# Reordering the handover from the last image's attention to the text rows in a fused embed, attention and mixture-of-experts kernel

**Profile.** How to read it: one execution, slowest core, us unless ns; L and a number is a source line. 1 busy time by engine, 2 the same in 40 slices (tenths; PEclk the granted TensorE clock), 3 DMA queues, 4 the chain that set the end, 5 groups by cost and what they waited for, 6 DMA issues and landing times.

```text
span 711.5 us, 17836 instructions
## 1 busy us (share of the span) xinstructions
PE 604.2 (85%) x6944; PEld 496.3 (70%) x6945; DVE 346.5 (49%) x698; ACT 279.9 (39%) x703; POOL 266.4 (37%) x320
## 2 busy tenths in 40 slices
PE   6689999999998878962199999999999999999700
PEld 3456677676676655541189999999999999999600
DVE  4466887887887745445822232323232332323155
ACT  2557747667445242430023333332424233333223
POOL 5100101001021013431137676555555564546347
PEclk9879999999999985595589999999999999999955
DMA  7665764856211541068122222221222222222153
GB/s 249 205 238 159 239 217 153 271 171 220 78 47 39 231 169 71 2 234 337 18 82 38 37 35 39 33 41 30 38 36 37 37 37 37 37 37 35 17 148 125
DMA packets 36663, 76.52 MB, mean 108 GB/s; under 512 B 6176, under 2 KB 24800, under 8 KB 34432
## 3 DMA queue, kind: packets, MB, share of 16 engines
q1 hardware_dynamic: 26880, 64.17, 26.5%
q0 software_dynamic: 9728, 11.56, 10.4%
HBM read 62.98 MB, written 12.73 MB: 106 GB/s over the span
## 4 chain that ended last, share of the span: by engine, by line
PE 66%; DVE 10%; ACT 7%; issue 6%; DMA 3%; POOL 3%; POOLq 3%; DVEq 2%; ACTq 0%
PE quad L726 22%; PE bank L737 20%; DVE work L1141 3%; ACT region L976 3%; PE bank L1519 2%; DMA region<-table 2%; PE bank L1397 2%; PE bank L1497 2%; PE quad L1470 2%; DVE part L1079 1%; PE quad L1433 1%; PE bank L715 1%; PE quad L1407 1%; PE bank L1635 1%; PE quad L1437 1%
## 5 line engine op out<-in xcount | busy, mean ns | idle before, releaser
L726 PEld LDWEIGHTS quad<-work,scratch 128*128 128x128 f32 x1376 | 161.9, 194 | 3.7 <-ACT work L471 1.6
L726 PE MATMUL quad<-work,scratch 128*128 128x128 f32 x1376 | 162.5, 277 | 1.0 <-ACT work L471 1.0
L737 PE MATMUL bank<-region,work 128*128 x688 | 155.5, 380 | 0.0
L737 PEld LDWEIGHTS bank<-region,work 128*128 128x128 f32 x688 | 127.7, 191 | 15.4
L419 POOL DMA_INDIRECT sum_rows<-work x43 | 85.6, 1992 | 112.1 <-DVE work L652 109.1
L649 DVE TENSOR_TENSOR work<-bank,work 128x256 f32<-128x256 f32 x43 | 18.3, 425 | 179.1 <-PE bank L737 179.1
L471 ACT ACTIVATE work<-bank 128x256 f32<-128x256 f32 x43 | 16.5, 383 | 224.3 <-PE bank L715 224.3
L479 ACT ACTIVATE work<-quad,scratch 128x128 f32<-128x128 f32 x344 | 93.1, 390 | 4.6 <-PE quad L726 4.6
L1141 DVE TENSOR_REDUCE work<-quad 128x4 f32<-128x1024 f32 (+1 forms) x48 | 56.5, 1220 | 22.1 <-PE quad L1433 15.9
L944 ACT ACTIVATE region<-region 128x1000 f32<-128x1000 f32 x52 | 53.7, 1039 | 15.3 <-DMA region<-table 15.0
L976 ACT ACTIVATE region<-quad 128x1024 f32<-128x1024 f32 x48 | 46.7, 1028 | 32.7 <-PE quad L1470 31.2
(11 more groups left out here) (218 smaller groups left out, 800.5 us busy)
## 6 DMA issues: line engine op xcount, KB each, us to landing
region<-table SPq DMA_DIRECT2D x64, 500.0 KB, 4.6
region<-w SPq DMA_DIRECT2D x16, 1024.0 KB, 8.4
region<-sum_rows SPq DMA_DIRECT2D x9, 256.0 KB, 4.9
work<-x_patches SPq DMA_DIRECT2D x8, 256.0 KB, 5.1
n_rows<-region SPq DMA_DIRECT2D x8, 256.0 KB, 4.3
sum_rows<-region SPq DMA_DIRECT2D x8, 256.0 KB, 5.2
out<-region SPq DMA_DIRECT2D x8, 256.0 KB, 2.3
work<-b SPq DMA_DIRECT2D x1, 1024.0 KB, 6.0
```

The source lines that it names most:

```text
L726: last = nc.tensor.matmul(hid[par][c // 4][:, c % 4 * P:c % 4 * P + P], w1_cur[:, par, k, c * P:c * P + P], xg_t[:, k, :], start=(k == 0), ...
L737: last = nc.tensor.matmul(y_ps[par][:, 0:D], h_t[:, par, c, :], w2_sb[:, e, c, :], start=(c == 0), stop=(c == FC - 1))
```

**Timings so far.**

| what | value |
|---|---|
| median of 3 runs | 711.78 us |
| profiled execution, its own time | 713.58 us |
| profiled execution, span | 711.5 us |
| mean granted TensorE clock | 0.912 |
| PE busy | 604.2 us (85%) |
| DVE busy | 346.5 us (49%) |
| ACT busy | 279.9 us (39%) |
| POOL busy | 266.4 us (37%) |

**Task.**

```python
h = _L0_tok_ref(x, L0_tok_W, L0_tok_gamma)
h = jnp.concatenate([h, _L0_txt_ref(x_txt, L0_txt_weight)], axis=1)
h = h + _L0_attn_ref(_layernorm(h, axis=-1), ...)   # softmax((q k^T) * scale, causal) v, W_O
h = h + _L0_ffn_ref(_layernorm(h, axis=-1), ...)    # router, top 2 of 8 experts, layer norm inside
```

**Patch.** On VectorE, the maxima of the first text rows and the first reciprocal (`text_sums(0, 0)`) stand between the last image's contexts; its last context follows `text_sums(0, 1)`, and the logits of the image before stand behind the second maxima of b = 1. On TensorE, the first text scores stand ahead of the last image's `weigh(B - 1, 1, 1)`; the transposes for the router stand behind `text_scores(1, 0)` and the router's product behind `text_scores(1, 1)`. The wait for the logits moves from the first half of `text_turn(0, ...)` to the second.

```diff
--- before.py
+++ after.py
@@ -1302,25 +1302,28 @@
                 last.then_inc(s_tcx, 1)
 
             context(B - 1, 0, 0)
+            text_maxima(0, 0)
             context(B - 1, 0, 1)
-            for b in range(B + 2):
+            text_maxima(0, 1)
+            text_sums(0, 0)
+            context(B - 1, 1, 0)
+            for b in range(1, B + 2):
                 if b < B:
                     text_maxima(b, 0)
-                if 0 < b <= B:
+                if b <= B:
                     text_sums(b - 1, 1)
+                    if b == 1:
+                        context(B - 1, 1, 1)
                     text_turned_out(b - 1, 0)
                 if b < B:
                     text_maxima(b, 1)
-                if b == 0:
-                    router_logits(B - 2)
-                    context(B - 1, 1, 0)
-                    context(B - 1, 1, 1)
-                if b < B:
+                    if b == 1:
+                        router_logits(B - 2)
                     text_sums(b, 0)
+                if b <= B and b % 2:
+                    text_turned_out(b - 1, 1)
                 if b == 1:
                     after_attention(B - 1)
-                if 0 < b <= B and b % 2:
-                    text_turned_out(b - 1, 1)
                 if b == 2:
                     after_norm(B - 1, n2)
                 if b % TG == 1 and b > 1:
@@ -1623,10 +1626,11 @@
                 pe.wait_ge(s_tP, 2 * b + half + 1)
                 if b:
                     pe.wait_ge(s_tte[half], b)
-                elif half == 0:
+                else:
 
                     pe.wait_ge(s_cx, 4 * (B - 1) + 2)
-                    pe.wait_ge(s_lge, B - 1)
+                    if half:
+                        pe.wait_ge(s_lge, B - 1)
                 if b and b % TG == 0 and half == 1:
                     pe.wait_ge(s_ttx, b // TG)
                 for i in range(2):
@@ -1672,22 +1676,24 @@
                                                     skip_group_check=True)
                 last.then_inc(s_tpx, 1)
 
+            text_scores(0, 0)
             weigh(B - 1, 1, 1)
-            text_scores(0, 0)
             text_scores(0, 1)
             weigh_later(B - 1, 0)
             weigh_later(B - 1, 1)
-            norm2_turned(B - 2)
-            router(B - 2)
             for b in range(1, B + 2):
                 if b < B:
                     text_scores(b, 0)
+                if b == 1:
+                    norm2_turned(B - 2)
                 if b >= 2:
                     text_weigh(b - 2)
                 if b <= B:
                     text_turn(b - 1, 0)
                 if b < B:
                     text_scores(b, 1)
+                if b == 1:
+                    router(B - 2)
                 if b <= B:
                     text_turn(b - 1, 1)
                 if b == 1:
```

**Forecast.** The bound was the chain of waits between TensorE, VectorE, ScalarE and GpSimd through the handover. Projection start 3.5 us earlier plus about 1.3 us shorter projection gave 4.8 us: 711.8 - 4.8 = 707.0 us, range 702.0 to 711.8.

**After the run.** Change in run time: -0.68%.

The changed kernel took 703.65 us (median of 20 runs, 701.35 to 710.56) where the kernel before took 711.75 us (median of 20, 702.67 to 713.91). The ratio is 0.9932, with a 95% interval of 0.9902 to 0.9961: 4.8 us less, between 2.8 and 7.0 us. The medians lie further apart (8.1 us) than the ratio says, because the ratio compares mean times without the three highest runs of before, which lie over 1.5% above its fastest; with them the means are 5.5 us apart. Both kernels scatter by over 9 us (11.2 and 9.2 us), and the scatter goes with TensorE's mean granted clock: the changed kernel's slowest runs (708.16, 708.36 and 710.56 us) had 0.916, 0.917 and 0.912, its other 17 had 0.923 to 0.935.

The account below looks back on a forecast made before the run.

Parts of the forecast that it names:

- The size: Whole kernel: 4.8 us of gain reaches the end, 711.8 - 4.8 = 707.0 us.
- The case that was called likeliest, within 1%: Whole kernel: the time stays within 1% of before, chance 0.70; faster by over 1% had 0.22, slower 0.08.
- The start of the text rows: Handover: first text reciprocal moves from 264.3 to about 258.5 us, first transposes on TensorE from 265.85 to about 261.
- The projection: Output projection after image attention: starts at about 265.7 us instead of 269.18, 3.5 us gained, and runs about 1.3 us shorter.
- What carried it: Handover: GpSimd idled 14.35 us until the first text reciprocal, which VectorE reached only after the logits and two late contexts.
- The maxima: Text maxima on VectorE, behind the projection: begin near 270.2 us instead of 275.03.
- the text loop taken as unchanged: Text loop behind the handover: it and the routing stay unchanged, so the 4.8 us reach the end.
- The rival: Text rows: denser start loses full-clock stretches, TensorE's 23.49 us busy grow roughly 7 us, 714 us; slower by over 1%: 0.08.

**Why the prediction was right.**

The main cause of the measured gain of 4.8 us is the order of the handover between the last image's attention and the text rows. It is worth 3.6 to 4.3 us. With TensorE's clock held at full speed in both orders, by extra transposes in TensorE's waits (fillers), the old order took 703.09 us and the new one 698.79 us, and up to 0.7 us of this difference is the fillers' own, which held up the old order a little. Without fillers, executions with a mean granted clock of 0.926 or more took 707.0 us in the old order and 703.5 us in the new one. TensorE's clock decides the rest, and in a single comparison it can be the larger part: the fillers alone, in the old order, saved 7.5 us by the ratio of means and took the median from 712.37 to 703.09 us, and the two profiled executions lay 10.2 us apart.

- **The size.** 707.0 us was forecast, 4.8 us of gain; the ratio of 0.9932 is 4.8 us, and the median of 703.65 us lies in the range of 702.0 to 711.8 us. The case that was called likeliest, within 1%, is what the ratio says. That the two sizes agree to the tenth is partly luck: the gain is known only as 2.8 to 7.0 us, the medians give 8.1 us, and two terms of the sum do not hold up as they were added, as told below.
- **The start of the text rows.** The first text reciprocal was to come at about 258.5 us and the first transposes at about 261 us. They came at 258.08 and 260.06 us.
- **The projection.** The logits were to end near 264.5 us and the projection to start near 265.7 us, 3.5 us earlier. VectorE reached the logits at 263.49 us and the projection started at 264.44 us, 4.7 us earlier, or 4.3 us when both are counted from the same event ahead of the change, VectorE's first reciprocal of the last image's contexts. With the clock held in both orders it was 3.5 us. The projection ran in 1.89 us at the full clock where it had taken 3.40 us; 1.3 us was forecast for that and 1.5 us came. This term is the clock's and not the order's: with the clock held the projection took 1.89 us in either order.
- **What carried it.** The prediction put the delay on the first reciprocal, behind the logits and two late contexts. That is a part of it: with this one instruction moved alone the projection started 1.6 us earlier, and the kernel took 709.77 us, a ratio of 1.0001 with an interval from 0.9965 to 1.0038. VectorE's whole new order alone gave 1.5 us at the projection and 708.38 us, since VectorE then waited 2.19 us for text scores that TensorE wrote behind the router's product. Most of the rest needs the router's move behind those scores on TensorE: with fillers, VectorE's new order alone took 702.87 us, and with the router's move added, but without the earlier first scores, the kernel took 699.49 us. The first of these two lost up to 1.6 us to its own fillers at the lower clock, so how the gain splits between the engines stays open. From the code, TensorE's move can't stand by itself: in its old order VectorE would wait, ahead of the reciprocal, for logits that TensorE computes only behind the transposes which wait for the reciprocal.
- **A term that was left out: a copy on VectorE.** Between the projection and the text maxima the prediction counted only the shorter projection. The maxima were to begin near 270.2 us, 4.8 us earlier, and began at 268.20 us, 6.4 us earlier counted from the same event. The new order also has VectorE copy the second transposes out ahead of the projection's addition, and TensorE's first product with the values, which had waited 1.97 us for this copy, no longer waits for it. With the clock held, the maxima came 4.0 us earlier and the projection 3.5 us, so the copy is worth about 0.6 us by this estimate. No run moved it alone.
- **The step that failed: the text loop taken as unchanged.** Its instructions are, but its clock was not. The mean granted clock from 260 to 300 us was 0.57 before and 0.79 after, 34 and 17 us at the lower level, and an image of the loop took 5.91 us at that level and 4.52 us at the full one. So the two profiled executions are 10.2 us apart. From the last image's contexts to the first expert block it is 9.2 us, of which 4.4 us is what the two orders differ by when the clock is held (92.50 and 88.12 us, fillers' hold-up included) and about 4.8 us is left for the clock. The prediction named this clock, but only as a chance beside the sum and as the rival.
- **The rival.** A denser start that loses the clock in the loop, at 714 us, did not become the usual case, but its mechanism is there: three of the 20 runs took 708 to 711 us at a mean clock of 0.912 to 0.917. The usual case went the other way: 17 of the 20 executions had 0.92 or more, where 13 of 42 executions of the kernel before had. Why one execution keeps the clock longer than another of the same kernel was not found.

The Trainium skill, in "TensorE: Matmul & The Clock Gate", section "A second HAM failure mode: psum-queue depth-cycling", describes a TensorE that goes to and fro between the two levels when it idles shortly and often. The trace of the kernel before agrees: TensorE's waits in the text rows are 0.2 to 3.4 us long, its clock was 0.50 from 264 to 272 us, rose to a mean of 0.93 in the next 4 us, and fell to 0.50 again, and with most of those waits filled it stayed at 1.00. One run below, whose clock fell after a single wait of 0.81 us, shows that the waits are not the whole of it.

**What to carry to other kernels.**

When TensorE is part of a chain of short waits between four engines, price an earlier start at both clock levels, and compare two orders with TensorE's waits filled: that took the scatter from over 9 us to under 4 us here and made a difference of 4.3 us plain in 12 and 6 runs. Look in the trace for fillers that hold up real work (0.7 us in the old order here, 1.6 us in another kernel). Look for the first instruction of the next stage that stands behind a wait for the last one, on every engine of the chain at once; moving it on one engine alone can move the wait to the next, as VectorE's wait of 2.19 us for text scores did. And trust no single pair of profiles where the granted clock differs: this pair said 10.2 us, 20 runs each said 4.8 us by the ratio and 8.1 us by the medians.

**What the runs showed that was not expected.**

More work made the kernel faster. Transposes whose results nobody reads, 98 of them in TensorE's waits, took the kernel before from 712.37 to 703.09 us, as fast as the changed kernel with its 703.65 us.

The clock also fell where TensorE had hardly idled. In the kernel with VectorE's new order alone and fillers the timeline has TensorE busy but for 0.81 us from 257.31 us on, and its transposes run at the lower clock from 260.87 us on:

```profile
257.80 0.60 PE L1603 MATMUL bank<-ident 128*128 128x128 f32 x4
...
259.21 1.06 PE L1538 MATMUL bank<-work,region 128*128 128x8 f32 x8 [0.81 <-ACT region L981]
...
260.24 0.70 PE L1624 MATMUL quad<-region,scratch 32*32 32x288 f32 x16
260.87 1.12 PE L1647 MATMUL bank<-ident,scratch 128*128 128x128 f32 x4
```

Four transposes take 0.60 us in the first of these lines and 1.12 us in the last. In the kernel after, a wait of 1.54 us at about the same place was followed by 8 us at the full clock. What tips it was not found.
